# A token-embedding, Mamba-2 and one-expert feed-forward tower on one core: earlier pads, a fourth tap buffer, a new order of steps

## The chip, the cores and the metric

The kernel runs on one core of a Trainium2 chip. The metric is the device time of one execution in microseconds (us), as the median of the runs shown; less is better. The engines are TensorE (PE, with its weight loads as PEld), VectorE (DVE), ScalarE (ACT), GpSimd (POOL), and SyncE (SP), whose queue issues most DMAs.

## The reference

There are 4 sequences of 512 tokens and a model width of 192. The reference computes, in float32:

```
h = [row_emb[rows], col_emb[cols]]              # 2-d position from newline tokens
u = rmsnorm(layernorm(h))                       # then a Mamba-2 block
z, xBC, dt = split(u @ in_proj_W)               # 384 + 640 + 1 columns
xBC = silu(causal_conv4(xBC) + b)               # 4 taps, 640 channels
y  = ssd_scan(x, dt, A, B, C) + D * x           # one head of 384, state 128
r  = layernorm(h) + rmsnorm(y * silu(z)) @ out_proj_W
h1 = h + gelu(rmsnorm(r) @ mlp_W1) @ mlp_W2     # 192 -> 768 -> 192
top = argmax(layernorm(h1) @ Wg + bg)           # one of 4 experts for each token
out = h1 + expert_top(layernorm(h1))            # 192 -> 768 -> 192, gelu
```

## The kernel before

Everything is written out by hand: each engine has its own program, in order, and semaphores tie them together. An engine whose next instruction waits holds back all that stands behind it in its program. Matmuls in full precision are made of five products of split operands (`split_product`, L1589 is the helper that issues every matmul, so the tiles tell them apart).

**Convolution stretch.** The 640 convolution channels of 4 sequences are 20 steps (NB * NCT) of 128 channels by 512 tokens. For step n PE projects into PSUM bank n % 3 (`project_xbc`); ACT writes the last tap and the bias into `acc[n % 3]` (`tap`, L836); DVE adds the other three taps there (`conv`, L1179, three instructions of some 0.75 us); ACT applies SiLU (`silu`, L847). `project_xbc(n)` waits for `conv(n-3)`. The projection of z (`project_z`, `z_silu`, L857), the turning of u for the next sequence (`turn_u` on PE, `u_hi` on ACT, `u_lo` on DVE, L1171 and L1172) and the turning of x into token-major order (`xtok`, L851) are hung on steps by small tables (Z_STEPS, TURN_STEPS, U_STEPS, XTOK_STEPS). Softplus (L864) and the exponentials of the decays (`decays`, L869) each need ACT's table changed and changed back. At step 4 DVE sums the gate weights (`sum_gate`, L1198).

**Scan.** The scan runs in chunks of 128 tokens. A unit k is one chunk of one sequence, `scan(k)` on PE; 16 units stand in two groups of 8 (two sequences each). Ahead of a pair of units come the product of B and C (`bc`, bank 4) and `mask(j)` on DVE (L1209 multiplies by the decays, L1211 adds the diagonal). Behind a unit DVE gates the output with z and updates the state (`gate_and_state`, L1228, L1234 and L1236), ACT squares it (`square`, L877), PE turns it (`turn_gated`, L1726) and ACT keeps it (`keep_turned`, L884). From step 14 the units of the first group are interleaved with the convolution steps. POOL meanwhile multiplies gate weights (`gate_dots`, L639 to L642).

**Output product, residual, MLP.** `out_proj(q, t)` multiplies a turned tile by the output weights, DVE adds the residual (`residual`, L1294), ACT squares (`square_res`, L904), DVE scales (`res_scaled`, L1310), PE turns (`turn_res`), ACT and DVE split (`r_hi`, `r_lo`, L1317 and L1318), and `mlp_up` follows. `m1_hi` (ACT) and `m1_lo` (DVE, L1189 and L1191) split the MLP weights. Before, `out_proj(0, t)` uses PSUM banks 6 and 7, those of the scan's outputs, and the units of the second group come only after all four products of the first quarter.

**Experts.** Each token's row is scattered by POOL (L693) to a DRAM region of its expert, `sorted_rows`. The experts are then computed in 19 slots of 128 rows. The number of rows of an expert isn't a multiple of 128, so 128 dummy rows (a pad, 194 KB, DRAM to DRAM) are written behind each expert's rows. The slot tables come in three waves (`slot_table(k)`); slots 0 to 4, 5 to 8, and 9 to 18. SP loads for slot j the normalised rows (`load_x2`, DMA at L443) and the sum rows (`load_h1`, DMA at L451); PE turns the rows (`turn`, L1830 and L1831), then `up`, `turn_hidden` (L1927), `down`; DVE ends a slot in `add_h1` (L1550). SP's program for j from 2 to 7 is, in this order: `load_h1(j)`, if slot j + 3 begins a wave the wait of `stage_ready`, `load_x2(j + 3)`, and

```
if j + AHEAD == FIRST[2] - 2:              # j == 4
    sp.wait_ge(s["table_ready"], 3)        # slot_table(2), behind DVE's step j == 3
    sp.wait_ge(s["dummy_ready"], 16)
    for e in range(NE):                    # four pads, DMA at L484
```

The pads' places (`padi`, L1407 and L1408) are computed inside `slot_table(2)` from the counts that `read_ranks(TB - 1)` has read in DVE's step 0 already.

Of the kernel before, what the change touches and what calls it, by code (L numbers as in the profile page):

```python
# [89 lines left out]
def build(nc, a, out):  # L90
    with ExitStack() as ctx:
# [58 lines left out]
        acc = sb("acc", [P, 3, S])  # L150
# [66 lines left out]
        b1raw = acc[:].rearrange("p a s -> p (a s)").rearrange("p (e h) -> p e h", e=2)  # L217
# [14 lines left out]
        with ExitStack() as first:  # L232
# [58 lines left out]
            var2_ready r2_ready x2_ready f_ready ld_wg wg_summed hg_ready dots_ready m2g_ready rank_psum ranks_read  # L291
            pos_ready table_ready rows_half rows_third rows_last pads_ready loaded_even loaded_odd h1_even
# [39 lines left out]

        def out_bank(r):

            return (6, 7)[r % 2] if r < NB else r % 2
# [24 lines left out]
        def _(sp):  # L360
# [134 lines left out]
        def _(pool):  # L495
# [132 lines left out]
            def centre_gate():  # L628

                pool.wait_ge(s["wg_summed"], 1)  # L630
                link(g.tensor_scalar(wg_mean[:], wg_mean[:], 1.0 / D, None, ALU.mult))
# [97 lines left out]
            pow_gate(1)  # L729
            scale_b(1, 0)  # L730
            for b in range(PAIR, NB):
                scale_c(b)
            gate_dots(4)
            scale_b(1, 1)
            pow_res(0)
            gate_dots(5)
# [43 lines left out]
        def _(act):  # L780
# [50 lines left out]
            def tap(n):  # L831

                act.wait_ge(s["xbc_psum"], n + 1)
                if n >= 3:
                    act.wait_ge(s["silu_done"], n - 2)
                A.activation(acc[:, n % 3, :], ps[:, n % 3, :], ACT.Identity, bias=convb[:, n % NCT:n % NCT + 1],  # L836
                             scale=convw[:, n % NCT, TAPS - 1:TAPS]).then_inc(s["tap_ready"], 1)

            def silu(n):
# [7 lines left out]
                A.activation(dst, acc[:, n % 3, :], ACT.Silu).then_inc(s["silu_done"], 1)  # L847
# [58 lines left out]

            tap(0)
            tap(1)
            for n in range(NB * NCT):
                if n:  # L910
# [5 lines left out]
                if n in U_STEPS:  # L916
                    u_hi(U_STEPS[n])
# [7 lines left out]
                if n in XTOK_STEPS and n != 10:  # L925
                    xtok(XTOK_STEPS[n])
                if n + 2 < NB * NCT and n != 11:
# [3 lines left out]
                elif n == 10:  # L931
                    decays(0)
                    decays(1)
                    xtok(XTOK_STEPS[n])
# [7 lines left out]
            decays(3)  # L942
            square(6)
            keep_turned(4)
# [4 lines left out]
            keep_turned(6)  # L949
            xtok(14)  # L950
            keep_turned(7)
            xtok(15)
            first_norm_again(1)
            for t in range(NB):
                square_res(0, t)
# [40 lines left out]
            square(8)  # L996
            m1_hi(0)
            square_res(1, 0)
            square_res(1, 1)
            square(9)  # L1000
            m1_hi(1)
            square_res(1, 2)
            square_res(1, 3)
            keep_turned(8)
            square(10)
            keep_turned(9)
            square(11)
            keep_turned(10)
# [997 lines left out]
```

## Time and profile before

| | |
|---|---|
| median of 3 runs (lowest, highest) | 328.99 us (328.93, 329.72) |
| the profiled execution's own time | 328.29 us |
| its span | 326.5 us |
| mean granted clock of PE | 0.974 |
| PE busy | 273.3 us, 84% of the span |
| DVE busy | 214.9 us, 66% |
| ACT busy | 171.6 us, 53% |
| POOL busy | 161.7 us, 50% |
| DMA | 19.02 MB, mean 58 GB/s |

The profile is one execution. Busy time counts an engine's instructions; idle time in front of an instruction is put down to what released it. The granted clock is the share of full speed (2.4 GHz) that PE was given; it has two levels, 1.2 and 2.4 GHz. A busy share is an average over stages with different limits, so the stages are read one by one.

### The profile page before, as it was taken

What the parts mean: (1) busy time and instruction counts of PE and PEld (TensorE: products, weight loads), DVE (VectorE), ACT (ScalarE), POOL (GpSimd) and SP (SyncE); (2) the same over time, 40 slices, a digit from 0 to 9 for tenths busy, and PEclk for the clock granted to TensorE, in tenths of its full rate; (3) what the DMA queues carried; (4) which work ended last, traced back from release to release, by engine and by line L of the source; (5) the groups of instructions that cost most, each with busy time, mean ns of one, the idle gap of its engine ahead of it and who ended that gap; (6) DMA issues with size and microseconds to landing.
All of it is one profiled execution on the core that took longest, in us unless ns stands there. A gap on an engine that the chain in (4) does not pass through costs nothing.

```text
span 326.5 us, 5839 instructions
## 1 busy us (share of the span) xinstructions
PE 273.3 (84%) x1626; PEld 233.3 (71%) x1627; DVE 214.9 (66%) x605; ACT 171.6 (53%) x351; POOL 161.7 (50%) x204
## 2 busy tenths in 40 slices
PE   0678799869989777697999999988799299999981
PEld 0467697658656665465998989787788199999971
DVE  8789997765995539622357799957879134555540
ACT  1565659897869474346724945412345044445520
POOL 8339927879985295044771042605345033333332
PEclk9999989999999999979999999999999879999997
DMA  4391000000000001202217051122133422222110
GB/s 112 52 266 45 0 3 1 0 0 2 0 2 0 1 3 33 64 0 96 78 29 235 7 181 58 74 77 85 49 107 117 122 59 67 71 73 67 44 48 0
DMA packets 18299, 19.02 MB, mean 58 GB/s; under 512 B 5658, under 2 KB 15383, under 8 KB 18210
## 3 DMA queue, kind: packets, MB, share of 16 engines
q1 hardware_dynamic: 16338, 13.96, 16.1%
q0 software_dynamic: 1936, 4.76, 3.9%
q8 instruction: 12, 0.20, 0.3%
q14 instruction: 13, 0.11, 0.1%
HBM read 13.75 MB, written 6.04 MB: 61 GB/s over the span
## 4 chain that ended last, share of the span: by engine, by line
PE 42%; DVE 18%; issue 17%; ACT 13%; POOL 5%; SPq 2%; DMA 1%; DVEq 0%; ACTq 0%; POOLq 0%
PE ps L1589 34%; DVE acc L1179 4%; PE ps L1927 3%; POOL sorted_rows L693 3%; ACT xB L895 2%; PE ps L1726 1%; ACT acc L836 1%; POOL r L685 1%; DMA acc<-sorted_rows 1%; PE ps L1660 1%; ACT junk L904 1%; DVE stats L1140 1%; ACT xB L851 1%; ACT xch L847 1%; POOL rstd L551 1%
## 5 line engine op out<-in xcount | busy, mean ns | idle before, releaser
L1179 DVE SCALAR_TENSOR_TENSOR acc<-ps,convw,acc 128x511 f32<-128x511 f32 (+2 forms) x60 | 44.3, 746 | 4.2 <-ACT acc L836 2.7
L1589 PE MATMUL ps<-e1r,rT 128*128 (+1 forms) x190 | 37.4, 343 | 1.9 <-DVE rT L1430 1.9
L1589 PE MATMUL ps<-e,hidT 128*128 x228 | 37.9, 315 | 1.2 <-DVE acc L1550 1.1
L1589 PEld LDWEIGHTS ps<-e,hidT 128*128 128x128 f32 x228 | 33.9, 194 | 2.1 <-issue 2.1
L1589 PEld LDWEIGHTS ps<-e1r,rT 128*128 128x128 f32 (+1 forms) x190 | 30.4, 189 | 6.8 <-issue 2.3
L1589 PE MATMUL ps<-m,xch 128*128 128x196 f32 x192 | 33.5, 331 | 0.7 <-ACT xch L988 0.7
L1589 PEld LDWEIGHTS ps<-m,xch 128*128 128x128 f32 x192 | 31.6, 190 | 1.3 <-ACT xch L988 1.1
L1589 PE MATMUL ps<-rT,m1r 128*128 128x512 f32 x120 | 29.9, 401 | 3.0 <-DVE rT L1318 3.0
L992 ACT CAST rT<-ps 128x128 fp32r<-128x128 f32 x19 | 5.1, 266 | 49.3 <-PE ps L1831 46.9
L1589 PE MATMUL ps<-uT,winr 128*128 128x512 f32 x100 | 27.3, 404 | 4.4 <-DVE acc L1179 3.1
L767 POOL DMA_INDIRECT out_h<-acc,ids x19 | 18.9, 995 | 21.8 <-DVE acc L1550 21.0
L758 POOL TENSOR_TENSOR acc<-acc,b 128x192 f32<-128x192 f32 x19 | 11.2, 594 | 35.6 <-DMA acc<-sorted_rows 35.6
L1589 PEld LDWEIGHTS ps<-rT,m1r 128*128 128x128 f32 x120 | 22.2, 188 | 8.0 <-DVE rT L1318 3.2
L988 ACT ACTIVATE xch<-ps 128x512 f32<-128x512 f32 x24 | 14.3, 598 | 22.0 <-PE ps L1589 22.0
L1589 PEld LDWEIGHTS ps<-uT,winr 128*128 128x128 f32 x100 | 18.1, 191 | 8.7 <-issue 5.9
L1536 DVE TENSOR_TENSOR hidT<-ps,hidT 128x768 fp32r<-128x768 f32 x19 | 18.2, 958 | 9.2 <-ACT hidT L1066 9.0
L1429 DVE TENSOR_TENSOR rT<-ps,rT 128x128 fp32r<-128x128 f32 x19 | 5.5, 290 | 27.5 <-ACT rT L994 27.5
L685 POOL TENSOR_TENSOR r<-var_e,mhalf 128x4 f32<-128x4 f32 x4 | 4.1, 1030 | 38.4 <-DVE var_e L1337 38.4
L1066 ACT CAST hidT<-ps 128x768 fp32r<-128x768 f32 x19 | 15.2, 802 | 10.8 <-PE ps L1927 9.5
L1589 PE MATMUL ps<-winr,uT 128*128 128x390 f32 x80 | 17.6, 370 | 1.6 <-ACT dg L858 1.6
L836 ACT ACTIVATE acc<-ps,convb,convw 128x512 f32<-128x512 f32 x20 | 15.7, 783 | 5.9 <-PE ps L1589 5.7
L693 POOL DMA_INDIRECT sorted_rows<-xB,posi x16 | 16.2, 1014 | 4.6 <-issue 4.3
(264 smaller groups left out, 656.3 us busy)
## 6 DMA issues: line engine op xcount, KB each, us to landing
BCz<-in_L_ffn_W SPq DMA_DIRECT2D x4, 576.0 KB, 5.6
acc<-sorted_rows SPq DMA_DIRECT2D x19, 98.0 KB, 2.1
acc<-sorted_rows SPq DMA_DIRECT2D x19, 96.0 KB, 2.0
stg<-in_L_ffn_W SPq DMA_DIRECT2D x4, 384.0 KB, 3.4
stg<-in_L_ffn_W SPq DMA_DIRECT2D x8, 192.0 KB, 4.0
sorted_rows<-sorted_rows SPq DMA_DIRECT2D x4, 194.0 KB, 2.7
m<-in_L_attn_mlp_W SPq DMA_DIRECT2D x1, 576.0 KB, 5.0
stg<-in_L_attn_mlp_W SPq DMA_DIRECT2D x1, 384.0 KB, 4.8
```

Source lines behind the costliest of these rows:

```text
L685: g.tensor_tensor(r2[:, q * NB:(q + 1) * NB], var_e[:, q * NB:(q + 1) * NB], mhalf[:, 0:NB], ALU.pow).then_inc(s["r2_ready"], 1)
L693: g.indirect_dma_start(out=sorted_rows, out_offset=bass.IndirectOffsetOnAxis(posi[:, r:r + 1], 0), in_=row[:, r, :], in_offset=None).then_ ...
L758: g.tensor_tensor(slot_h[:, j % 2, 0:D], slot_h[:, j % 2, 0:D], b2[:, bass.ds(e * D, D)], ALU.add).then_inc(s["h1b_ready"], 1)
L767: g.indirect_dma_start(out=out, out_offset=bass.IndirectOffsetOnAxis(ids[:, j % 2:j % 2 + 1], 0), in_=yo[:, j % 2, :], in_offset=None, bou ...
L836: A.activation(acc[:, n % 3, :], ps[:, n % 3, :], ACT.Identity, bias=convb[:, n % NCT:n % NCT + 1], scale=convw[:, n % NCT, TAPS - 1:TAPS] ...
L895: last = A.activation(x1[q][:, t, :], h0[:, m, 0:D], ACT.Identity, bias=nmr[:, m:m + 1], scale=rstd2[:, b, 0, c:c + 1])
L988: A.activation(hT[:, c, :], ps[:, up_bank(n), :], ACT.Gelu).then_inc(s["gelu_done"], 1)
L1066: A.copy(hidT[:, par, 0, :], ps[:, 5:7, :].rearrange("p a s -> p (a s)")[:, 0:DF]).then_inc(s["hidT_hi"], 1)
L1179: ins = V.scalar_tensor_tensor(acc[:, n % 3, d:S], ps[:, n % 3, 0:S - d], convw[:, n % NCT, k:k + 1], acc[:, n % 3, d:S], ALU.mult, ALU.add)
L1536: V.tensor_tensor(hidT[:, par, 1, :], ps[:, 5:7, :].rearrange("p a s -> p (a s)")[:, 0:DF], hidT[:, par, 0, :].bitcast(F32), ALU.subtract) ...
L1589: return T.matmul(o, l, r, start=start, stop=stop)
L1927: last = T.transpose(ps[:, 5 + c // 4, (c % 4) * P:(c % 4 + 1) * P], hid[:, par, c * P:(c + 1) * P], ident[:])
```

## The change

The change has five parts.

1. Pads: their places are computed in DVE's step j == 1 (`pad_starts`, with a semaphore of its own), and SP writes them in its steps 3 (one), 4 (two) and 5 (one), each behind that step's `load_x2`.
2. `acc` has four tap buffers; ACT's order at steps 9 and 10 is changed: the decays of sequence 0 at step 9, tap 12, the decays of sequence 1, then the SiLU of step 9.
3. The sum of the gate weights moves from DVE to two small matmuls at the start of PE's stretch (`sum_gate`), read by ACT (`mean_gate`); z, u and turning steps sit at other step numbers. `turn_u` comes ahead of `xtok` in a step.
4. The units of the second group are interleaved with the output products of both quarters and with the turned tiles, on PE, DVE, ACT and POOL.
5. The output products use banks 0 and 1; the first `bc` uses bank 7, at step 12.

```
-        acc = sb("acc", [P, 3, S])
+        acc = sb("acc", [P, 4, S])
-        Z_STEPS = {1: 1, 3: 2, 4: 3, 7: 4, 8: 5, 11: 6, 12: 7}
-        TURN_STEPS = {0: 1, 5: 2, 7: 3}
-        U_STEPS = {1: 1, 6: 2, 8: 3}
+        Z_STEPS = {1: 1, 2: 2, 3: 3, 7: 4, 8: 5, 11: 6, 12: 7}
+        TURN_STEPS = {0: 1, 4: 2, 7: 3}
+        HI_STEPS = {1: 1, 5: 2, 7: 3}
+        LO_STEPS = {1: 1, 6: 2, 8: 3}
+        PAD_STEPS = {3: (0,), 4: (1, 2), 5: (3,)}
+        def g_bank(j):
+            return 4 if j else 7
         def out_bank(r):
-            return (6, 7)[r % 2] if r < NB else r % 2
+            return r % 2
...
                 load_x2(j + AHEAD, (j + AHEAD) % 2)
-                if j + AHEAD == FIRST[2] - 2:
-                    sp.wait_ge(s["table_ready"], 3)
+                for e in PAD_STEPS.get(j, ()):
+                    sp.wait_ge(s["pad_ready"], 1)
                     sp.wait_ge(s["dummy_ready"], 16)
-                    for e in range(NE):
-                        pad = sp.value_load(padi[0:1, e:e + 1], min_val=0, max_val=DUMMY - P)
-                        sp.dma_start(sorted_rows[bass.ds(pad, P), :], sorted_rows[DUMMY:DUMMY + P, :]
-                                     ).then_inc(s["pads_ready"], 16)
+                    pad = sp.value_load(padi[0:1, e:e + 1], min_val=0, max_val=DUMMY - P)
+                    sp.dma_start(sorted_rows[bass.ds(pad, P), :], sorted_rows[DUMMY:DUMMY + P, :]
+                                 ).then_inc(s["pads_ready"], 16)
...
+            def pad_starts():
+                link(V.tensor_tensor(padf[:], cnt[:, :, 0], region[:, 0, :], ALU.add))
+                V.tensor_copy(padi[:], padf[:]).then_inc(s["pad_ready"], 1)
...
+            def mean_gate():
+                act.wait_ge(s["wg_psum"], 1)
+                A.activation(wg_mean[:, 0, :], ps[:, 3, 0:NE], ACT.Identity, scale=1.0 / D
+                             ).then_inc(s["wg_summed"], 1)
             tap(0)
+            mean_gate()
             tap(1)
             for n in range(NB * NCT):
+                if n == 10:
+                    tap(n + 2)
+                    decays(1)
                 if n:
                     silu(n - 1)
...
-            def sum_gate():
-                dve.wait_ge(s["ld_wg"], 16)
-                V.tensor_reduce(wg_mean[:, 0, :], wgb[:].rearrange("p d e -> p e d"), AX.X, ALU.add
-                                ).then_inc(s["wg_summed"], 1)
...
+            def sum_gate():
+                pe.wait_ge(s["bcb_ready"], NB)
+                mm(ps[:, 3, 0:NE], ones[:], rawA[:, 0:NE], stop=False)
+                mm(ps[:, 3, 0:NE], ones[0:KB, :], rawB[0:KB, 0:NE], start=False).then_inc(s["wg_psum"], 1)
```

The order of the second group on DVE and on PE after the change (m stands for `mlp_up`):

```
DVE: gate_and_state 6, 7; mask_decays 2, 3; mask 4; residual (0,0), (0,1); gate_and_state 8; mask 5;
     residual (0,2); gate_and_state 9; residual (0,3); gate_factors 1; gate_and_state 10; mask 6;
     res_stats 0; gate_and_state 11; residual (1,0); m1_lo; gate_and_state 12; mask 7; res_scaled 0;
     residual (1,1), (1,2), (1,3); sum_dots; gate_and_state 13; r_lo 0; res_stats 1; gate_factors 2;
     gate_and_state 14, 15
PE:  turn_gated 4; out_proj (0,0); bc 4; xtok 12; out_proj (0,1); turn_gated 5; scan 8; out_proj (0,2);
     xtok 13; scan 9; out_proj (0,3); turn_gated 6; xtok 14; scan 10; turn_gated 7; out_proj (1,0);
     xtok 15; scan 11; turn_gated 8; out_proj (1,1); scan 12; turn_gated 9; out_proj (1,2);
     turn_gated 10; out_proj (1,3); turn_res 0; scan 13; turn_gated 11; m 0, 1; scan 14;
     turn_gated 12; m 2, 3; scan 15; turn_gated 13; m 4, 5; turn_gated 14, 15
ACT: ... keep_turned 7; xtok 15; first_norm_again 1; square 9; m1_hi 0; keep_turned 8; square 10;
     m1_hi 1; square_res (1,0); keep_turned 9; square_res (1,1); square 11; keep_turned 10;
     square_res (1,2), (1,3); r_hi 0; ...
POOL: ... scale_b (1,0); gate_dots 4; pow_gate 1; scale_b (1,1); gate_dots 5; pow_res 0; scale_b (1,2); ...
```

## Rows read from the trace of the kernel before

**Rows 1.** The page's chain that ended last, share of the span by engine.

```profile
PE 42%; DVE 18%; issue 17%; ACT 13%; POOL 5%; SPq 2%; DMA 1%; DVEq 0%; ACTq 0%; POOLq 0%
```

**Rows 2.** Windows by stage: length, busy us of five engines, clock, DMA share, GB/s.

```profile
26.15:99.80 73.65, 64.93 (x320) 52.13 (x321) 61.93 (x110) 56.46 (x102) 60.19 (x76) 0.98 0.00 1
99.80:155.30 55.50, 45.40 (x221) 33.40 (x220) 27.56 (x64) 31.41 (x80) 24.90 (x28) 0.97 0.10 29
224.40:261.55 37.15, 26.88 (x176) 23.92 (x176) 25.60 (x109) 12.45 (x30) 15.37 (x19) 0.96 0.33 100
```

**Rows 3.** Timeline of the expert loop's start: start, length, engine, line, idle before.

```profile
247.04 0.33 SPq L443 DMA_DIRECT2D acc<-sorted_rows  x1
...
252.97 2.03 PE L1589 MATMUL ps<-e1r,rT 128*128 x10 [0.43 <-DVE rT L1430]
253.08 4.54 SPq L484 DMA_DIRECT2D sorted_rows<-sorted_rows  x4
...
259.57 0.34 SPq L443 DMA_DIRECT2D acc<-sorted_rows  x1
...
261.55 0.47 PE L1830 MATMUL ps<-ident,acc 128*128 128x128 f32 x1 [6.55 <-DMA acc<-sorted_rows]
```

**Rows 4.** Timeline of PE, the turns of the next two slots.

```profile
267.64 0.27 PE L1830 MATMUL ps<-ident,acc 128*128 128x128 f32 x1
...
272.00 0.27 PE L1830 MATMUL ps<-ident,acc 128*128 128x128 f32 x1
```

**Rows 5.** Source line L443, the 19 loads of normalised rows, issue to landing.

```profile
DMA to landing us min/median/max: 1.9/2.0/2.9
```

**Rows 6.** The page's DMA issues: the four pads, KB each, us to landing.

```profile
sorted_rows<-sorted_rows SPq DMA_DIRECT2D x4, 194.0 KB, 2.7
```

**Rows 7.** Timeline of DVE in the convolution stretch.

```profile
42.87 1.53 DVE L1198 TENSOR_REDUCE wg_mean<-wgb 128x4 f32<-128x768 f32 x1
...
50.77 0.69 DVE L1171 TENSOR_TENSOR uT<-ps,uT 128x512 fp32r<-128x512 f32 x1 [1.85 <-ACT uT L801]
...
58.76 0.69 DVE L1171 TENSOR_TENSOR uT<-ps,uT 128x512 fp32r<-128x512 f32 x1 [2.03 <-ACT uT L801]
...
71.57 2.32 DVE L1179 SCALAR_TENSOR_TENSOR acc<-ps,convw,acc 128x511 f32<-128x511 f32 x3 [2.32 <-ACT acc L836]
77.19 0.42 DVE L1209 TENSOR_TENSOR MT<-ps,ex_first 128x256 f32<-128x256 f32 x1 [3.30 <-PE ps L1589]
...
81.17 2.31 DVE L1179 SCALAR_TENSOR_TENSOR acc<-ps,convw,acc 128x511 f32<-128x511 f32 x3
```

**Rows 8.** Timeline of ACT, one change of table.

```profile
64.88 1.28 ACT L869 ACT_TABLE_LOAD   x1
```

**Rows 9.** Timeline of PE in the second scan group.

```profile
114.64 0.81 PE L1589 MATMUL ps<-xB,MT 128*128 128x384 f32 x2
115.29 0.81 PE L1589 MATMUL ps<-xB,Bw 128*128 128x384 f32 x2
...
116.38 2.12 PE L1589 MATMUL ps<-wout,BCz 128*128 128x192 f32 x12
...
137.40 1.43 PE L1589 MATMUL ps<-rT,m1r 128*128 128x512 f32 x5 [2.95 <-DVE rT L1318]
...
151.66 0.49 PE L1726 MATMUL ps<-ident,BCz 128*128 128x128 f32 x3
```

**Rows 10.** Timeline of DVE in the second scan group.

```profile
121.71 2.05 DVE L1211 TENSOR_TENSOR MT<-MT,d_diag 128x256 f32<-128x256 f32 x1
...
126.59 1.01 DVE L1189 SCALAR_TENSOR_TENSOR m1r<-stg,n2A,m1r 128x768 fp32r<-128x768 f32 x1
```

**Rows 11.** Timeline of POOL, same stretch.

```profile
121.26 2.20 POOL L639 TENSOR_TENSOR dots<-m,wgb 128x768 f32<-128x768 f32 x1
```

**Rows 12.** Windows where PE's clock was low, columns as in rows 2.

```profile
39.90:43.15 3.25, 3.25 (x11) 3.24 (x10) 3.15 (x6) 1.29 (x2) 2.08 (x3) 0.50 0.02 5
...
137.40:142.30 4.90, 4.90 (x12) 2.82 (x13) 1.38 (x3) 0.00 (x0) 0.00 (x0) 0.65 0.00 0
```

More of the change, by code:

```diff
@@ L924, in _ @@
                     tap(n + 2)
-                if n in XTOK_STEPS and n != 10:
+                if n in XTOK_STEPS:
                     xtok(XTOK_STEPS[n])
-                if n + 2 < NB * NCT and n != 11:
+                if n + 2 < NB * NCT and n not in (10, 11):
                     tap(n + 2)
@@ L949, in _ @@
             keep_turned(6)
+            square_res(0, 0)
+            square_res(0, 1)
             xtok(14)
+            square(8)
+            square_res(0, 2)
+            square_res(0, 3)
             keep_turned(7)
@@ L994, in turn @@
                 A.copy(xTr[0:KB, par, 3, :], ps[0:KB, 0, P:2 * P]).then_inc(s["xT_copied"], 1)
-            square(8)
+            square(9)
             m1_hi(0)
+            keep_turned(8)
+            square(10)
+            m1_hi(1)
             square_res(1, 0)
+            keep_turned(9)
             square_res(1, 1)
-            square(9)
-            m1_hi(1)
+            square(11)
+            keep_turned(10)
             square_res(1, 2)
             square_res(1, 3)
[L1004 to L1008, printed above, removed]
             r_hi(0)
@@ L1272, in _ @@
                     negative_mean(step // NCT)
-                if step in U_STEPS:
-                    u_lo(U_STEPS[step])
-                if step == 4:
-                    sum_gate()
+                if step in LO_STEPS:
+                    u_lo(LO_STEPS[step])
                 k = step - SCAN0
@@ L1445, in _ @@
             gate_and_state(7)
+            mask_decays(2)
+            mask_decays(3)
+            mask(TB)
             residual(0, 0)
-            mask_decays(2)
             residual(0, 1)
-            mask_decays(3)
+            gate_and_state(8)
+            mask(TB + 1)
             residual(0, 2)
-            mask(TB)
+            gate_and_state(9)
             residual(0, 3)
             gate_factors(1)
+            gate_and_state(10)
+            mask(TB + 2)
             res_stats(0)
-            gate_and_state(8)
+            gate_and_state(11)
             residual(1, 0)
+            m1_lo()
+            gate_and_state(12)
+            mask(TB + 3)
+            res_scaled(0)
             residual(1, 1)
-            mask(TB + 1)
-            gate_and_state(9)
             residual(1, 2)
             residual(1, 3)
-            res_scaled(0)
-            m1_lo()
-            gate_and_state(10)
+            sum_dots()
+            gate_and_state(13)
+            r_lo(0)
             res_stats(1)
-            mask(TB + 2)
-            gate_and_state(11)
-            sum_dots()
-            gate_and_state(12)
-            r_lo(0)
-            mask(TB + 3)
-            gate_and_state(13)
             gate_factors(2)
@@ L1870, in _ @@
             turn_gated(5)
+            scan(8)
             out_proj(0, 2)
             xtok(13)
+            scan(9)
             out_proj(0, 3)
-            bc(TB)
             turn_gated(6)
             xtok(14)
+            scan(10)
             turn_gated(7)
+            out_proj(1, 0)
             xtok(15)
-            for k in range(UNITS, 2 * UNITS):
-                scan(k)
-                if k < UNITS + 2:
-                    out_proj(1, 2 * (k - UNITS))
-                    out_proj(1, 2 * (k - UNITS) + 1)
-                else:
-                    turn_gated(k - 2)
-                if k == 11:
-                    turn_res(0)
-                for n in {12: (0,), 13: (1, 2), 14: (3, 4), 15: (5,)}.get(k, ()):
-                    mlp_up(n)
+            scan(11)
+            turn_gated(8)
+            out_proj(1, 1)
+            scan(12)
+            turn_gated(9)
+            out_proj(1, 2)
+            turn_gated(10)
+            out_proj(1, 3)
+            turn_res(0)
+            scan(13)
+            turn_gated(11)
+            mlp_up(0)
+            mlp_up(1)
+            scan(14)
+            turn_gated(12)
+            mlp_up(2)
+            mlp_up(3)
+            scan(15)
+            turn_gated(13)
+            mlp_up(4)
+            mlp_up(5)
             turn_gated(NT - 2)
```

68 lines of the change are left out of this document (30 added, 38 removed).

## The prediction, made before the changed kernel had run

> **What bounds the kernel now.** I read the page's chain of waits first, then windows by stage, then each engine's timeline where PE idles. The chain lies on PE for 42% of the span and changes between the other engines for much of the rest [rows 1]: no single engine is the limit. The windows show where PE is not full [rows 2]. In the convolution stretch PE is busy 64.93 of 73.65 us, in the second scan group 45.40 of 55.50, at the start of the expert loop 26.88 of 37.15. Between the last two PE is nearly full and nothing is edited; behind the loop's start PE is full as well. So a gain can come from three places, and I work out each; the gains add up, since each stage begins when the one before has ended.
>
> **Part 1, the pads.** SP stops at its step 4 until DVE's third table is ready, then issues four pads in 4.54 us, and only then loads the rows of slot 8, at 259.57. PE had ended the products of slot 7 at about 255.0 (252.97 + 2.03) and turns slot 8 at 261.55, after 6.55 us of idle [rows 3]. Behind it PE runs at a lowered clock: this turn to the next takes 267.64 − 261.55 = 6.09 us, a slot at full clock 272.00 − 267.64 = 4.36 [rows 3, 4]. That is 1.73 lost behind the stall, and it goes with the stall.
>
> After the change the places of the pads are known by about 241.4 (two small operations behind DVE's `place`, at a point where DVE waits for ACT), so pad 0 goes out behind the load of slot 6, and pads 1 and 2 behind the load of slot 7, issued at 247.04 [rows 3]. A pad holds SP for about 1.29 us (the distance of the four: a first issue at 253.08, the last ending 4.54 later, whose own issue is some 0.5), a load for about 1.2. So SP is free at about 250.1, the sum rows of slot 5 go out at 250.9, and slot 8's rows at 252.0 (two pads and two loads behind 247.04: 5.0). They land 1.9 to 2.9 later [rows 5], at 253.9 to 254.9, PE wants them at 255.0 or, as the third table is two operations shorter, at 254.6. What is late next: slot 9's rows wait for pad 3, issued at 253.3 and landing 2.7 later [rows 6], so they are issued at 256.9 and land by 258.8 to 259.8; PE wants them at 259.3. That is just in time, with at most 0.5 lost. **Gain 6.55 + 1.73 = 8.3**; bounds 6.5 (both loads late by a landing time of 2.9, and 0.9 of contention with POOL's scatters) and 8.7.
>
> **Parts 2 and 3, the convolution stretch.** DVE is the busiest resource for its length: its 20 convolutions take 2.31 us each [rows 7] and `project_xbc(n)` waits for `conv(n-3)`. I count how far DVE's program moves forward. The sum of the gate weights leaves it: 1.44, its 1.53 less the 0.09 by which the next convolution overlaps it. The wait of 1.85 ahead of the third sequence's `u_lo` goes, since `turn_u` and `u_hi` come one step earlier while `u_lo` stays at its step: by my working ACT has copied at 45.3, DVE arrives at 47.5. The wait of 2.03 ahead of the fourth goes in the same way, copied at 52.9, DVE there at 53.5 [rows 7]. So `conv(9)` starts 5.3 earlier, at 54.9. Then ACT is the limit: it must do the two tables (one change costs 1.28 [rows 8]), four exponentials, taps, z and token copies. The fourth buffer lets tap 12 go ahead of the second exponentials, so DVE waits 0.5 for it and not for the whole block, but `conv(13)` still waits 2.3, as it does now (2.32 [rows 7]). The wait of 3.30 for the first mask moves behind `conv(14)`: with `bc(0)` at step 12 the mask is free early, but `gate_and_state(0)` now waits some 1.8 for the first unit, because PE works without a gap from the turning of tile 5 to that unit. I find `conv(15)` at 76.7, where it stands at 81.17 now [rows 7]: 4.5 earlier. From there on the steps are the same chain as now.
>
> The two matmuls of the sum aren't in the trace of before. They fall into PE's idle time ahead of 26.15, while DVE splits u, so I take 0; at worst they hold it up by two small matmuls and the ACT read between two taps, 0.6, and a gain is excluded, because the work is new there. **Gain 4.5**; bounds 1.5 (the sum alone) and 6.5 (the waits go and ACT keeps up).
>
> **Parts 4 and 5, the second scan group.** I laid out the new order by hand, in the times of before. The pieces are 0.65 for a product of a unit (114.64 to 115.29), so 1.3 for the output and 0.65 for the state, and 1.0 for an output product (half of 2.12) [rows 9]. Unit 8 starts at 108.0 as soon as DVE has made its mask, and not at 114.6. PE then has work without a long gap up to 126.4 (five units, five output products, tiles turned). Then comes the weak place. `out_proj(1, 3)` waits for `residual(1, 1)`, and on DVE that stands behind `m1_lo`, which waits for ACT's `m1_hi(1)` (I get 124.9), itself takes 1.0 twice [rows 10], and is followed by unit 12's gating, mask 7 and `res_scaled(0)`, 1.3: the residual is there at 130.5. So PE idles 4.1 us there, and 1.9 more for `r_lo(0)` at 134.7. The last MLP product ends at 147.2, now at 151.66 [rows 9]: 4.5 earlier. But my pieces are at full clock, and the trace shows half the clock behind a wait of 2.95 [rows 9, 12], where 4.90 us ran at a mean of 0.65. I expect the same behind 4.1 us, and take 1.5 off, about (1 − 0.65) × 4.90 = 1.7 less a part that hides in the wait for `r_lo`. **Gain 3.0**; bounds −2 (no unit gains from the interleaving and the waits add up) and 4.5 (no fall of the clock).
>
> The banks (0 and 1 for the output product, 7 for the first `bc`) take away waits and add none that ends last: bank 0 is free when the first exponentials of sequence 2 have been read, long before `turn_gated(4)` has ended. They cost nothing by themselves; they are what allows the order.
>
> The row of DVE's diagonal add shows a resource that the new order loads differently: it took 2.05 us from 121.71 [rows 10], and ended just after POOL's multiply, which ran from 121.26 to 123.46 [rows 11]; the operation ahead of it, of the same shape, takes 0.42 [rows 7]. In the new order `gate_dots(4)` runs at 108.2 to 112.1, beside mask 5, and `gate_dots(5)` at 115.9 to 119.8, beside mask 6. In my layout both masks are ready some 3.8 us before their unit on PE, and still 2.7 before it if they are held up, so I put nothing in the sum. The Trainium skill says of this (SBUF — State Buffer, Who interferes with whom) that a DVE instruction with two SBUF inputs and a GpSimd instruction that reads SBUF exclude one another for the whole instruction. By that rule the trace agrees; it would leave the sum as it is while the slack holds, and 4.8 us worse (the third rival) where it is gone.
>
> **The sum.** 8.3 + 4.5 + 3.0 = 15.8. Against the profiled execution's own 328.29 that gives 312.5; the median of the runs is 0.7 above it, so I forecast **313.2**. The likeliest case's own range is 310.5 to 315.5.
>
> **Rivals.**
> - *The second group gives nothing.* For it speaks that DVE's and ACT's programs cross there: ACT's `m1_hi(1)` stands behind `square(10)`, DVE's `m1_lo` behind `residual(1, 0)`. Against it, unit 8 starts 6 us early. Time 313.2 + 3.0 = 316.2, up to 318.2 at the lower bound. Chance 0.17.
> - *The convolution stretch gives only the sum.* ACT is full from the softplus on, and new gaps of 2.5 us on PE could lower its clock as one of 2.0 did at 39.9 (3.25 us at 0.50 [rows 12]). Time 313.2 + 3.0 = 316.2. Chance 0.10.
> - *The shared resource decides.* Three masks, each blocked for 1.6 (2.05 − 0.42) with PE behind it, 4.8: 318.0. This is the rule named above, if the slack is gone. Chance 0.05.
> - *The pads still hold SP.* If loads queue behind pads for 3.5 more: 316.7; chance 0.04. If the pads aren't earlier at all, 313.2 + 8.3 = 321.5; chance 0.02.
> - *Slower.* In the new order each of the 8 units of the second group closes a round trip from PE through DVE and ACT back to PE, and each waits as long as the one long wait of now, 2.95 [rows 9]: 8 × 2.95 = 23.6 more, less the 12.8 of the other parts: 328.99 + 10.8 = 339.8. It decides from 1.6 us a unit (12.8 / 8). Against it: the state products are ready when PE comes, in my layout, for seven of eight units. Chance 0.03.
>
> **How the numbers follow.** The forecast has 0.58; 0.01 is left for faster than 309.5. The range 309.5 to 319.0 takes in the forecast with its bounds and the first three rivals. A difference of 0.3% (1 us) is about what a measurement of this kernel can tell from none. Faster by more: 0.95; within: 0.02, a mixture of the worst bounds; slower: 0.03.
>
> **What would show it.** Right: PE's idle time of 6.55 ahead of L1830 gone and no low clock behind it; SP's pads as three groups between 243 and 254 less the shift; L1198 gone from DVE, and L1171 without 1.85 and 2.03 ahead; the first seg product about 4.5 earlier; in the second group a PE wait of about 4 us ahead of the last output product of quarter 1, released by DVE, with a low clock behind it. Wrong: a new wait of PE on `acc<-sorted_rows`; a longer ACT queue at the exponentials; several waits of 2 us and more between the units 8 to 13.

## The result, and the profile of the changed kernel

The changed kernel takes 324.38 us (median of 4 runs, 323.18 to 325.12); the kernel before, on the same chip, 329.36. The ratio is 0.9838, 95% interval 0.9805 to 0.987. It was forecast at 313.2, in a range of 309.5 to 319.0: the direction is right, the size isn't, and the time lies outside the range. The profiled run took 325.12 us, with a span of 323.4.

The windows by stage come first. Their borders are the first projection, the first seg product of the second half, the first output product of the last two quarters, the turn of slot 0 and the turn of slot 18. The kernel before, cut in this way (columns as in [rows 2]):

```profile
26.15:99.81 73.66, 64.94 (x320) 52.14 (x321) 61.94 (x110) 56.47 (x102) 60.20 (x76) 0.98 0.00 1
99.81:155.32 55.51, 45.41 (x222) 33.41 (x220) 27.55 (x64) 31.42 (x80) 24.91 (x28) 0.97 0.10 29
155.32:217.07 61.75, 59.77 (x334) 54.31 (x332) 45.30 (x169) 31.78 (x57) 23.25 (x21) 1.00 0.30 93
217.07:306.88 89.81, 79.53 (x520) 73.83 (x521) 51.83 (x187) 35.45 (x87) 32.73 (x40) 0.96 0.28 79
```

The changed kernel, same borders:

```profile
28.33:99.40 71.07, 64.85 (x322) 51.77 (x321) 60.36 (x108) 56.22 (x103) 57.88 (x73) 0.98 0.00 1
99.40:158.52 59.12, 47.01 (x222) 35.91 (x220) 31.17 (x64) 31.07 (x80) 25.57 (x29) 0.91 0.09 28
158.52:221.64 63.12, 61.30 (x333) 55.95 (x331) 46.74 (x169) 31.75 (x56) 22.88 (x20) 0.97 0.30 91
221.64:303.71 82.07, 78.35 (x520) 72.29 (x520) 51.83 (x186) 35.45 (x87) 32.72 (x40) 1.00 0.31 86
```

Set beside the forecast, in us (minus is shorter):

| stage | measured | forecast |
|---|---|---|
| up to the first projection | +2.2 | 0 |
| convolution stretch | −2.6 | −4.5 |
| second scan group | +3.6 | −3.0 |
| MLP stretch up to slot 0 | +1.4 | 0 |
| expert loop, slots 0 to 18 | −7.7 | −8.3 |
| sum | −3.1 | −15.8 |

The second scan group became longer, and DVE's busy time in it rose from 27.55 to 31.17 us though its work there is the same. That is the first thing to follow. DVE's timeline of the changed kernel, where unit 8 is made ready:

```profile
104.59 6.79 DVE L1227 SCALAR_TENSOR_TENSOR ex_last<-ex_last,dt,upto 128x128 f32<-128x128 f32 x8
111.46 0.42 DVE L1216 TENSOR_TENSOR MT<-ps,ex_last 128x256 f32<-128x256 f32 x1
111.92 0.42 DVE L1218 TENSOR_TENSOR MT<-MT,d_diag 128x256 f32<-128x256 f32 x1
```

The source line of these eight mask decays, shortest, median and longest in ns:

```profile
L1227 DVE SCALAR_TENSOR_TENSOR ex_last<-ex_last,dt,upto x8: 343/897/2267, 104.6 to 110.2; 128x128 f32<-128x128 f32 x8
```

POOL's timeline at the same place:

```profile
105.33 2.02 POOL L617 TENSOR_TENSOR ex_last<-ex_last,BCz 128x384 f32<-128x384 f32 x2
107.30 0.67 POOL L628 TENSOR_TENSOR Bw<-xB,wB 128x256 f32<-128x256 f32 x1
107.93 2.23 POOL L643 TENSOR_TENSOR dots<-m,wgb 128x768 f32<-128x768 f32 x1
110.24 0.99 POOL L645 TENSOR_TENSOR dots<-dots 128x384 f32<-128x384 f32 x1
```

And PE's:

```profile
107.08 0.49 PE L1734 MATMUL ps<-ident,BCz 128*128 128x128 f32 x3
112.40 1.65 PE L1597 MATMUL ps<-xB,MT 128*128 128x384 f32 x2 [4.83 <-DVE MT L1218]
113.84 1.49 PE L1597 MATMUL ps<-xB,Bw 128*128 128x384 f32 x2
...
136.82 1.22 PE L1597 MATMUL ps<-wout,BCz 128*128 128x192 f32 x6 [3.31 <-DVE xB L1299]
```

The same eight instructions took 2.26 us in the kernel before (1.13 and 1.13, in two groups of four), when POOL had nothing to multiply. Here one of them takes 2267 ns, as long as POOL's product beside it. PE waits 4.83 us for the mask behind them, and the two products that take 0.81 each at full clock [rows 9] then take 1.65 and 1.49. The reader sees here how one group on DVE shows three times: as busy time of DVE, as a wait of PE, and as slow matmuls behind that wait. The wait of 3.31 at 136.82 is the weak place that was forecast at 4.1.

The pads did as forecast. SP's timeline of the changed kernel:

```profile
246.75 0.33 SPq L449 DMA_DIRECT2D acc<-sorted_rows  x1
247.91 0.65 SPq L488 DMA_DIRECT2D sorted_rows<-sorted_rows  x1
...
251.22 0.34 SPq L449 DMA_DIRECT2D acc<-sorted_rows  x1
252.40 1.93 SPq L488 DMA_DIRECT2D sorted_rows<-sorted_rows  x2
...
257.62 0.56 SPq L488 DMA_DIRECT2D sorted_rows<-sorted_rows  x1
```

The turns of slots 8 and 9 on PE:

```profile
259.74 0.33 PE L1841 MATMUL ps<-ident,acc 128*128 128x128 f32 x1
...
264.47 0.27 PE L1841 MATMUL ps<-ident,acc 128*128 128x128 f32 x1
```

Slot 8 has no wait where [rows 3] shows 6.55, and the next turn follows after 4.73 us and not after 6.09; a slot at full clock takes 4.36 [rows 4], so 0.4 of the gain is still missing here.

### The profile page after: what moved, and what is told of

It is laid out like the page before. It is cut to its first block, busy times and chain, and to the rows that moved or that the text cites. A ratio compares the mean times of both kernels' runs of the same rounds, so it can differ in the third digit from the quotient of the medians.

```text
span 323.4 us, 5852 instructions
## 1 busy us (share of the span) xinstructions
PE 279.9 (87%) x1630; PEld 239.4 (74%) x1631; DVE 218.7 (68%) x604; ACT 171.3 (53%) x352; POOL 161.7 (50%) x203
## 4 chain that ended last, share of the span: by engine, by line
PE 31%; issue 15%; DVE 8%; POOL 5%; ACT 2%; DMA 2%; SPq 2%; DVEq 0%; POOLq 0%; ACTq 0%
PE ps L1597 26%; PE ps L1952 3%; POOL sorted_rows L697 3%; DMA acc<-sorted_rows 2%; POOL r L689 1%; DVE ex_last L1227 1%; SPq L443 1%; POOL out_h L771 1%; DVE hidT L1543 1%; PE ps L1734 1%; ACT xB L899 1%; PE ps L1841 1%; DVE e1r L1443 1%; ACT junk L881 1%; ACT hidT L1079 0%
## 5 line engine op out<-in xcount | busy, mean ns | idle before, releaser
L1597 PE MATMUL ps<-e,hidT 128*128 x228 | 37.0, 311 | 1.2 <-DVE acc L1557 1.1
L1597 PEld LDWEIGHTS ps<-e,hidT 128*128 128x128 f32 x228 | 32.9, 190 | 2.2 <-issue 2.1
L1597 PE MATMUL ps<-uT,winr 128*128 128x512 f32 x100 | 28.0, 414 | 0.5 <-DVE acc L1192 0.5
L771 POOL DMA_INDIRECT out_h<-acc,ids x19 | 18.9, 995 | 18.6 <-DVE acc L1557 17.8
L1002 ACT ACTIVATE xch<-ps 128x512 f32<-128x512 f32 x24 | 14.3, 598 | 26.1 <-PE ps L1597 26.1
L1597 PE MATMUL ps<-wout,BCz 128*128 128x192 f32 x96 | 19.6, 359 | 3.3 <-DVE xB L1299 3.3
L1235 DVE TENSOR_TENSOR BCz<-ps,BCz 128x384 f32<-128x384 f32 x16 | 8.8, 553 | 18.4 <-PE ps L1597 18.4
L1597 PEld LDWEIGHTS ps<-wout,BCz 128*128 128x128 f32 x96 | 18.0, 216 | 3.8 <-issue 3.5
```

What stands on the lines that cost most here:

```text
L771: g.indirect_dma_start(out=out, out_offset=bass.IndirectOffsetOnAxis(ids[:, j % 2:j % 2 + 1], 0), in_=yo[:, j % 2, :], in_offset=None, bou ...
L1002: A.activation(hT[:, c, :], ps[:, up_bank(n), :], ACT.Gelu).then_inc(s["gelu_done"], 1)
L1235: V.tensor_tensor(zs[:, m, :], ps[:, 6 + p, 0:DI], zs[:, m, :], ALU.mult).then_inc(s["gated"], 1)
L1597: return T.matmul(o, l, r, start=start, stop=stop)
```

## The experiments

Eleven further kernels ran, and the changed kernel once more. The times of before that stand beside them are 329.5 to 329.6. Some pairs that are set side by side below were measured at different times; the changed kernel itself gave 324.38 and then 322.60, so a difference of 1 or 2 us between such a pair shows little. Parts are numbered as in the prediction.

**Theory A:** POOL's multiplies, moved ahead in part 5, hold DVE's mask decays up; this and the clock behind it is what parts 4 and 5 lost. **Rivals:** the gain of the pads or of the convolution stretch failed in itself; or the new order of the group is bad without any block.

### Parts alone

`pads_only` is the kernel before with part 1 alone, `conv_only` with parts 2 and 3 alone.

> The kernel before with part 1 alone (early pad starts, pads in SP's steps 3, 4, 5). Theory: the stall ahead of slot 8's turn and the low clock behind it go, whatever the other parts do: 7 to 8.3 us less than before, about 321.5. Rival (the pads gained little, and the missing microseconds of the whole change were lost there): under 4 us less, with a wait of PE on acc<-sorted_rows of 2 us and more.

Measured: 321.41 us, ratio 0.976 (0.9723 to 0.9797), 8.2 less than before, as it was priced. The profiled execution (320.37) shows that the agreement is in part luck of the clock: slots 0 to 18 take 83.51 us there and not 89.81, which is 6.3 less, with a stretch at low clock at 231 to 235 that before doesn't have, and the second scan group, which this edit doesn't touch, is 1.7 shorter (53.83 and not 55.51), because it ran at full clock.

> The kernel before with parts 2 and 3 alone (fourth tap buffer, new step numbers, the gate sum on PE, bank 7 for the first product of B and C). In the profile of the changed kernel the stretch from the first projection to the segment products of sequence 2 is 2.6 us shorter, against 4.5 forecast, with a low clock in its middle. Theory (it gives what its own stretch shows): 2 to 3 us less, about 326.5. Rival (the start of the stretch, 2.2 us later in that profile, belongs to the new matmuls of the gate sum): 0 to 1 us less, and the first projection starts near 28 in this profile too, not near 26.

Measured: 328.82 us, ratio 0.9995 (0.9968 to 1.0022). The stretch is 2.5 us shorter (26.22 to 97.37), but little of it reaches the end. The stretch is as the theory has it and the time is the rival's, but the rival's cause is not there: the first projection starts at 26.22 and not near 28. Two of this kernel's three stretches at low clock ahead of the expert loop, where before has two [rows 12]:

```profile
66.00:70.00 4.00, 3.67 (x14) 3.68 (x15) 2.25 (x3) 2.48 (x5) 3.92 (x5) 0.58 0.00 0
...
152.00:156.00 4.00, 4.00 (x18) 3.88 (x17) 0.32 (x1) 4.00 (x10) 3.92 (x4) 0.58 0.00 0
```

`pads_conv` has parts 1, 2 and 3: the changed kernel without its second group.

> The kernel before with parts 1, 2 and 3, that is the changed kernel without parts 4 and 5. Theory (parts 4 and 5 as written cost time because the mask decays run beside POOL's multiplies): the gains of pads_only (8.2) and of the shorter convolution stretch (2.5) both stand: 318.5 to 321.0 us, 3.5 to 6 less than the changed kernel, and unit 8 starts within 0.5 us of its place in conv_only once the start of the first projection is taken off. Rival (parts 2 and 3 give nothing at the end, as conv_only by itself measured): 321 to 322, the time of pads_only. Second rival (the changed kernel's time comes from something the three parts share, not from parts 4 and 5): 323 to 325.

Measured: 318.62 us, ratio 0.9697 (0.9637 to 0.9756). So three of the five parts give 10.9 together, of which 2.8 for the stretch, and the whole change is 4.0 to 5.8 us worse than they are (322.60 and 324.38). In this execution the same place ran at full clock:

```profile
66.00:70.00 4.00, 3.60 (x21) 3.39 (x22) 2.25 (x3) 3.42 (x7) 3.92 (x5) 1.00 0.01 4
26.30:95.90 69.60, 63.34 (x322) 50.43 (x321) 60.78 (x109) 56.22 (x103) 59.86 (x75) 1.00 0.00 1
```

The stretch is 69.60 long, 4.1 less than before. That sets a stretch at full clock beside one that had its clock low at 39.90 to 43.15 [rows 12]. With one stretch at low clock between 66 and 72 in both, it is 71.15 (`conv_only`) against 72.96 (`before_pool`, told below, whose program is that of before up to there), 1.8 less. So parts 2 and 3 are worth 1.8 to 4.1 us by these executions; none shows the stretch of before at full clock. Unit 8 moves forward with it, by more than the 0.5 that the expectation allowed.

`group_only` is the kernel before with parts 4 and 5 alone.

> The kernel before with parts 4 and 5 alone (scan units between turned tiles, other banks, the new orders of POOL, DVE and ACT for the second group). Theory: the eight mask decays run beside POOL's scale and gate multiplies and take 6 to 7 us together (4.5 before), unit 8 starts no earlier than 1 us before its place in the kernel before, and the time is 0 less to 4 more than before: 329 to 334 us. Rival (as the prediction had it: the group gains 3.0): the decays take 4.5 or less and the time is 326 to 327.

Measured: 333.46 us, ratio 1.0124 (1.0082 to 1.0167): 3.9 slower than before. Its decays:

```profile
106.51 6.79 DVE L1222 SCALAR_TENSOR_TENSOR ex_last<-ex_last,dt,upto 128x128 f32<-128x128 f32 x8
```

6.79 again. (The eight took 2.26 before, and not the 4.5 that the expectation names.) Its profile is 4.5 us longer than that of before: 1.6 of this is a late first projection, at 27.74, and 2.3 is the second group, 57.78 long. The decays and the wait of PE behind them, 4.84, are those of the changed kernel. So the loss sits in parts 4 and 5, whatever stands beside them; the rival that an earlier part had failed falls.

### POOL's order alone, in the kernel before

`before_pool` changes only the order on POOL:

```
-            pow_gate(1)
-            scale_b(1, 0)
             for b in range(PAIR, NB): scale_c(b)
+            scale_b(1, 0)
             gate_dots(4)
+            pow_gate(1)
...
```

> The kernel before with POOL's new order alone (scale_c 2 and 3 ahead of scale_b(1,0), then gate_dots(4), then pow_gate(1)); nothing else is changed. Theory (GpSimd's work beside DVE's mask_decays of sequences 2 and 3 blocks them): their eight instructions, 2.3 us before, take 4 to 7 us, the mask of unit 8 comes 2 us or more later, and the kernel is slower by 1 to 4 us. Rival (the 6.8 us of the changed kernel come from DVE's own new order, in which the eight stand together): they keep their 0.3 us each, and the time is the same within 1 us.

Measured: 329.70 us, ratio 1.0004 (0.9977 to 1.0032). DVE's decays in it:

```profile
L1220 DVE SCALAR_TENSOR_TENSOR ex_last<-ex_last,dt,upto x8: 339/722/2300, 105.8 to 112.1; 128x128 f32<-128x128 f32 x8
```

They are blocked as the theory says, 6.46 us in all, though DVE's order is that of before, but the expected loss doesn't come. Counted from the first seg product, unit 8 starts 2.5 later, while the product behind `r_lo` starts only 0.6 later, behind the same wait of 2.95 us as before [rows 9]. So most of the block is hidden by slack in the old order.

### The block taken away

`after_wait` is the changed kernel with one line more:

```
                 chunk_ends(b)
+            pool.wait_ge(s["lm_ready"], NB)
             for b in range(PAIR, NB): scale_c(b)
```

`lm_ready` reaches NB when the last decay is done, so POOL multiplies behind them.

> The changed kernel, where POOL waits for mask_decays of all four sequences (lm_ready 4) ahead of scale_c of sequence 2, so that its multiplies can't run beside DVE's eight instructions. Theory (the block is the cause of PE's 4.8 us wait for the mask of unit 8): the eight take 2.3 us, the wait of PE shrinks to 1 us or less, the low clock behind it goes, and the kernel is 3 to 6 us faster than the changed one, 318.5 to 321.5. Rival (PE would wait there anyway, for the token tiles or for the state product): same time as the changed kernel within 1 us, as PE's wait moves to another releaser.

Measured: 317.65 us, ratio 0.9632 (0.9586 to 0.9679): 6.7 less than the changed kernel's 324.38, 4.9 less than its 322.60, and a little faster than expected. Its slowest run, 318.94, is faster than the fastest of the changed kernel's eight, 320.38. Its timelines of DVE, POOL and PE:

```profile
104.00 2.18 DVE L1228 SCALAR_TENSOR_TENSOR ex_last<-ex_last,dt,upto 128x128 f32<-128x128 f32 x8
...
106.73 0.87 DVE L1219 TENSOR_TENSOR MT<-MT,d_diag 128x256 f32<-128x256 f32 x1
```

```profile
106.31 2.14 POOL L617 TENSOR_TENSOR ex_last<-ex_last,BCz 128x384 f32<-128x384 f32 x2 [1.65 <-issue]
```

```profile
107.65 0.91 PE L1598 MATMUL ps<-xB,MT 128*128 128x384 f32 x2 [0.67 <-DVE MT L1219]
...
130.36 2.26 PE L1598 MATMUL ps<-wout,BCz 128*128 128x192 f32 x6 [3.31 <-DVE xB L1300]
```

The decays are 4.6 shorter. 0.45 of that is lost again, since POOL's scaling now runs beside the diagonal add, which takes 0.87 and not 0.42. So unit 8 starts 8.8 behind the first seg product and not 13.0, 4.2 earlier. The group is 53.13 long and not 59.12: the other 1.8, by difference, goes with the clock, which stays up behind a wait of 0.67. The MLP stretch has no low clock in this execution and is 1.3 shorter. A wait that was added made the kernel faster.

`group_wait` is `group_only` with the same line.

> group_only with one wait more: POOL's second loop of state scalings starts after the last segment sums are ready, so that its multiplies wait until the mask decays are through or beside them only for a short time. Theory: the decays take 2.2 to 3 us for the eight, unit 8 starts 4 to 5 us earlier than in group_only, the time is 4 to 7 us less than group_only and 1 to 4 less than before: 325.5 to 328.5 us. Rival (the block is hidden behind other work): within 1 us of group_only.

(What the line waits for are the decays themselves, not the segment sums that the expectation names.) Measured: 328.46 us, ratio 0.9942 (0.9904 to 0.998): 5.0 less than `group_only`, 1.1 less than before; the interval is 0.7 to 3.2 less, and its ten runs lie between 325.31 and 331.03. So parts 4 and 5 without the block give about 1 us by the medians. Beside parts 1 to 3 it is the same, 317.65 against the 318.62 of `pads_conv`, though their intervals overlap. In the profiles their own stage gives more: with one stretch at low clock in each, the second group is 53.13 long in `after_wait` and 55.51 before, 2.4 less.

### Which of POOL's multiplies block

`dots_wait` has the wait further down, ahead of `gate_dots(4)` alone:

```
             scale_b(1, 0)
+            pool.wait_ge(s["lm_ready"], NB)
             gate_dots(4)
```

> The changed kernel with POOL waiting for the last mask decay only ahead of gate_dots(4), so that the two state scalings (2.0 us) and the scaling of B (0.7) may still run beside the decays, and the 3.8 us of gate_dots(4) may not. Theory (whatever POOL multiplies beside them holds the decays up for its own length): the eight decays take 2.2 + 2.7 = 4.9 us, between 2.2 (after_wait) and 6.8 (after), unit 8 starts about 2 us earlier than in the changed kernel and the time is 321 to 323 us. Rival (only the gate multiplies hold DVE up): decays 2.2 to 3 us, the time that of after_wait, 317 to 319. Second rival (only the state scalings do): decays 6 us or more, 323 to 325.

Measured: 319.14 us, ratio 0.9715 (0.9641 to 0.9788). DVE's and POOL's timelines of this kernel:

```profile
102.59 4.05 DVE L1228 SCALAR_TENSOR_TENSOR ex_last<-ex_last,dt,upto 128x128 f32<-128x128 f32 x8
106.73 0.42 DVE L1217 TENSOR_TENSOR MT<-ps,ex_last 128x256 f32<-128x256 f32 x1
107.19 1.99 DVE L1219 TENSOR_TENSOR MT<-MT,d_diag 128x256 f32<-128x256 f32 x1
```

```profile
103.33 2.01 POOL L617 TENSOR_TENSOR ex_last<-ex_last,BCz 128x384 f32<-128x384 f32 x2
105.31 0.66 POOL L628 TENSOR_TENSOR Bw<-xB,wB 128x256 f32<-128x256 f32 x1
106.72 2.18 POOL L643 TENSOR_TENSOR dots<-m,wgb 128x768 f32<-128x768 f32 x1 [0.75 <-DVE ex_last L1228]
```

Neither number expected came: 4.05 us, between the theory's 4.9 and the rival's 3. The excess over 2.18 is 1.87, about the two state scalings (2.01) and not the scaling of B behind them. The time lies just above that of the rival and below that of the theory. Unit 8 starts 11.85 behind the first seg product, 1.15 earlier than in the changed kernel, where 2 was expected. In the changed kernel the same sum is 2.18 + 1.87, then 1.92 for the decay that `gate_dots(4)` holds (2267 − 343 ns), and about 0.8 for the last, beside L645 (it starts at 110.2 and ends at 111.4, and takes 0.34 alone): 6.8, as measured. The blocked add moved one place on, from the decays to the diagonal (1.99 and not 0.42), while L1217, whose one input is in PSUM, ran its 0.42 in between. The Trainium skill (SBUF — State Buffer, Who interferes with whom) says that a DVE instruction with two SBUF inputs and a GpSimd instruction that reads SBUF exclude one another, the first to issue holding the other off for its whole length. The rows of the decays, of both adds and of L1217 agree; the 0.66 of L628, beside which at least two decays must have run, is not explained by it here.

### The weak place at out_proj(1, 3)

`m1_early` is `after_wait` with the split of the MLP weights moved to where both engines idle:

```
ACT:         keep_turned(5)
+            m1_hi(0)
+            m1_hi(1)
...
DVE:         gate_factors(1)
+            m1_lo()
...
             residual(1, 0)
-            m1_lo()
```

> after_wait with the first W1 split moved: both m1_hi right behind keep_turned(5) on ScalarE, where it idles for 4.4 us, and m1_lo behind gate_factors(1) on DVE, where it idles for 2.3 us, so that residual(1,1) has no W1 work ahead of it. Theory (the 3.3 us PE wait ahead of out_proj(1,3) comes from m1_lo standing ahead of residual(1,1), as the prediction's term of 4.1 had it): that wait falls to 1 us or less, the low-clock microseconds behind it (130 to 133) go, and the time is 2 to 4.5 us less than after_wait: 313 to 316 us. Rival (the wait only moves: r_lo waits for the same norms of the second group's residuals): the wait ahead of the first m1 product grows by what the other loses, and the time is within 1 us of after_wait's 317.7.

Measured: 314.49 us, ratio 0.9552 (0.9509 to 0.9596), 3.2 less than `after_wait`. PE in it:

```profile
126.96 1.21 PE L1598 MATMUL ps<-wout,BCz 128*128 128x192 f32 x6 [0.76 <-DVE xB L1300]
...
132.99 2.60 PE L1598 MATMUL ps<-rT,m1r 128*128 128x512 f32 x10 [1.68 <-DVE rT L1324]
```

The wait falls from 3.31 to 0.76, the low clock behind it is gone (there is one at 146 to 150 instead), and the wait ahead of the MLP product stays at 1.68 instead of growing. The rival falls.

### The convolution stretch

`buf3` is `pads_conv` with three tap buffers and both exponentials at step 10, as before.

> pads_conv with the fourth tap buffer and ScalarE's new order at steps 9 and 10 undone (three buffers, both exponentials at step 10 as before); the sum of the gate weights on PE and the new step tables stay. Theory (the fourth buffer matters little, since conv(13) waits 2.3 us for ScalarE with it and without it): the stretch from the first projection to the seg(2) product is at most 1.0 us longer than in pads_conv, and the time is 318.6 to 320. Rival (the buffer brings the stretch's gain): the stretch is longer by 2 us or more and the time is 320.5 to 321.5, that of pads_only.

Measured: 319.23 us, ratio 0.97 (0.9641 to 0.976), against 318.62 for `pads_conv`. The stretch is 71.56 long (26.30 to 97.86), 2.0 more than that execution of `pads_conv`, but its own was at low clock at 68 to 71, and `conv_only`, with four buffers and the low clock too, has 71.15. Like against like the buffer is worth 0.4. By its length the run fits the rival, by its time the theory, so the length alone settles nothing; the comparison at equal clock speaks for the theory. Its reason doesn't hold as written: `conv(13)` waits 4.36 us for ACT with three buffers and 2.27 with four. What the buffer saves there comes back as DVE's wait for the first mask, 0.53 here and 2.15 in `conv_only`.

`xtok_early` is `m1_early` with one copy on ACT moved:

```
                 if n == 10:
                     tap(n + 2)
+                    xtok(XTOK_STEPS[n])
                     decays(1)
...
-                if n in XTOK_STEPS:
+                if n in XTOK_STEPS and n != 10:
```

> m1_early with ScalarE's token copy of step 10 moved ahead of decays(1) and its two table loads. Theory (the prediction's missing 2.0 us of the convolution stretch are this: PE waits 2.7 us for that copy, falls to the low clock behind it, and so the first mask and the first gated output wait): that PE wait goes or falls under 1 us, no low clock at 67 to 71 us, the first mask's wait of 2.15 us shrinks, the first seg product of the second half comes 1.5 to 3 us earlier, and the time is 311.5 to 313.5 us against m1_early's 314.5. Rival (DVE is the limit and the copy is only moved): the stretch within 0.5 us of m1_early's, the time 314 to 315.

Measured: 310.65 us, ratio 0.9427 (0.9366 to 0.9488), 3.8 less than `m1_early` and faster than expected. PE in `m1_early`:

```profile
66.42 0.55 PE L1669 MATMUL ps<-ident,xch 128*128 128x128 f32 x3 [2.70 <-ACT xB L856]
...
66.83 2.87 PE L1598 MATMUL ps<-winr,uT 128*128 128x390 f32 x10
```

PE in `xtok_early`:

```profile
64.51 2.02 PE L1599 MATMUL ps<-winr,uT 128*128 128x390 f32 x10 [0.37 <-issue]
```

The wait of 2.70 is gone, the product behind it takes 2.02 and not 2.87, and DVE has no wait for its first mask. That wait of DVE in the changed kernel, then in `pads_conv`, where PE waited 2.69 for the copy but kept its full clock:

```profile
73.99 0.42 DVE L1216 TENSOR_TENSOR MT<-ps,ex_first 128x256 f32<-128x256 f32 x1 [2.14 <-PE ps L1597]
```

```profile
70.49 0.42 DVE L1214 TENSOR_TENSOR MT<-ps,ex_first 128x256 f32<-128x256 f32 x1 [0.60 <-PE ps L1595]
```

So the late copy leaves 0.6 of the wait, and the low clock makes the other 1.5. The windows by stage of `xtok_early`, the first two:

```profile
26.35:94.62 68.27, 63.75 (x321) 50.50 (x321) 60.49 (x109) 56.06 (x103) 59.56 (x75) 1.00 0.00 1
94.62:144.11 49.49, 43.36 (x221) 32.78 (x220) 27.32 (x64) 31.02 (x80) 26.31 (x29) 1.00 0.11 33
```

The stretch is 5.4 shorter than before and the group 6.0; both run at full clock, and those of before don't. Against `pads_conv`, whose stretch ran at full clock too, the move of the copy is worth 1.3 us (69.60 − 68.27). This is the fastest kernel of the case, 18.9 us under before and 11.9 under the 322.60 of the changed kernel, on the same chip.

### The changed kernel once more

> The changed kernel once more, beside the other three. Theory (the first projection's place, 26.15 us in before and 28.33 in the changed kernel's profile, comes from how long PE's table products stay slow in one execution, and not from the change, since m1_early with the same start had 26.3 or so): the profile's start falls at either place, 26.2 or 28.3, and where it is 26.2 the other stretches keep their lengths (71.1 us for the convolution stretch, eight decays 6.8 us, the wait of 4.8 us ahead of unit 8). Rival (the change delays the start): 28.3 again, with the slow x36 group. Time 323 to 325.5 either way.

Measured: 322.60 us, ratio 0.9779 (0.9687 to 0.9871), from two pairs of runs: 324.65 and 324.98, 320.54 and 320.38. The profiled one is of the upper pair, with its first projection at 28.15 and the decays at 6.79. The theory allowed for either place, so this run doesn't tell the two apart by itself. 1.4 of the 2.2 us by which the start is late come from table products ahead of the stretch, x36, here of the changed kernel, then of `m1_early`, the same programs up to there:

```profile
20.59 3.06 PE L1597 MATMUL ps<-tabs,onehot 128*128 128x96 bf16 x36
```

```profile
20.30 1.70 PE L1598 MATMUL ps<-tabs,onehot 128*128 128x96 bf16 x36
```

Of 14 profiled executions 4 start at 27.7 to 28.4 and 10 at 26.1 to 26.4. `after_wait` is among the late, and `m1_early` and `dots_wait`, which have its program up to there, are not: the start isn't a matter of the edit. That it differs from run to run of one kernel is only argued, from the two pairs.

## Why the prediction missed

**Part 1, held.** 8.3 forecast, 8.2 measured alone (329.57 − 321.41), of which some is luck, as said above. The mechanism is seen in the slots: in the changed kernel slots 0 to 18 are 7.7 shorter, and 0.4 of the missing 0.6 is slot 9, which the forecast allowed to come up to 0.5 late. (A pad holds SP for 1.35 by [rows 3], (4.54 − 0.5) / 3, and not for 1.29; that moves nothing.)

**Parts 2 and 3, right in mechanism, too high in size.** 4.5 forecast; 2.6 in the changed kernel, and 1.8 to 4.1 by which executions are set side by side. L1198 and the two waits for u went: `conv(9)`, forecast at 54.9, starts at 55.01 in `pads_conv`. The step that missed is that the wait for the first mask "moves behind conv(14)": DVE waited 2.14 us for it in the changed kernel and 0.60 in `pads_conv`. PE was late with the first `bc`, since it had waited 2.70 us for ACT's token copy, which stands behind the second exponentials, and had then run at half clock (69 to 73 in the changed kernel, 0.59). I had checked for DVE what ACT's long block holds back, and not for PE. `xtok_early` shows it: with the copy ahead of the block the stretch is 2.9 shorter than in `m1_early`, 1.3 of it the copy itself, by the comparison at full clock, and the rest the clock.

**Parts 4 and 5, wrong.** The sentence that failed is "Unit 8 starts at 108.0 as soon as DVE has made its mask". From the first seg product that is 8.2 us; it was 13.0 in the changed kernel and 8.8 in `after_wait`. The layout was in the times of before, and there the decays take 1.13 for four, with nothing on POOL beside them; in the changed kernel the eight took 6.79. The rule of the shared resource was in the prediction, and I applied it to the diagonal adds alone, because the row that had shown it was one of them [rows 10, 11]. The adds of masks 5 and 6, which I had feared for, took 0.42 and 0.43 in the changed kernel. The decays have two SBUF inputs as well, and the new order puts the two scalings and `gate_dots(4)` right beside them. The rival of the shared resource priced it at 4.8 us, close to the 4.6 that the decays grew by, but in the wrong place, where there was slack, and its chance of 0.05 was far too low; its time, 318.0, had no clock behind the block. The second term, the wait ahead of `out_proj(1, 3)`, was forecast at 4.1 and was 3.31, and the wait for `r_lo` at 1.9 and was 1.68. Without the block the parts give about 1 us by the medians and 2.4 in their own stage, where 3.0 was forecast.

**What no step had.** The start (2.2) and the low clock at 158 to 161, in the MLP stretch (1.4). Together with the second group (6.6), the convolution stretch (1.9) and the loop (0.6) they make the 12.7 us by which the span of 323.4 is above the 310.7 (326.5 − 15.8) of the forecast.

## What to carry to other kernels

When a step is moved on one engine, list what the other engine runs beside its new place, instruction by instruction, and apply a rule on a shared resource to all that meet its condition, not to the one that showed it. The block costs nothing that could be measured where the order has slack (`before_pool`), and nearly all of itself where the order was packed to use that slack. A wait that keeps two engines apart can then pay: one line took 4.9 to 6.7 us off. And a long block on one engine, such as a change of table with its exponentials, must be checked against every engine that waits for what stands behind it.

## What the hardware showed beside this

- The block goes both ways. In `m1_early` POOL's small power operation took 1.72 us from 113.49 while DVE ran L1203 (1.01 from 113.32); elsewhere the same operation takes 1.02.
- Waits and clock: behind the wait of 4.83 in the changed kernel the clock stayed at its lower level for 5.0 us (112.40 to 117.40, 0.50), in `group_only` for 5.7 and in `after_again` for 4.6, behind the same wait. Behind waits of 2.7 it fell in `conv_only` and stayed up in `pads_conv`; it also fell at 158 to 161, where the trace shows no wait above 1.23 ahead. One such place was worth 1.55 us in the convolution stretch (71.15 in `conv_only`, 69.60 in `pads_conv`), so an estimate of a change in this kernel is uncertain by about that much for each. In `conv_only` 2.5 us of gain shrank to 0.8 in the span, with one more such place than before; a part measured alone can hide its own gain. What decides where the clock falls stays open.
